# Attention over two sequences as one stream of sixteen heads, its weights in eight loads, and side steps of the scan at other items

## What was changed

Scan: the side steps move by an item or trade places. Expert stage: the one load of the attention weights ahead of chunk 4 becomes eight, beside chunks 8 to 15, and each split waits for its own. Attention: heads 0 to 15 of the two sequences go through one loop on every engine; K of the next sequence is projected after the transposes of head 5, V (into bank 5 rather than 0) after those of head 6, their high and low parts are made at the end of items 7 and 8, and the residual add of the first sequence stands at the end of item 9.

```diff
 scan, PE:   out projection of the block before   q == 9  ->  q == 10
             bc_proj                              q == 13 ->  q == 14
             dt_proj                              q == 17 ->  q == 18
 scan, ACT:  bc_high                              q == 17 ->  q == 18
             softplus_ln                          q == 24 ->  q == 25
             x_raw(i + 2, 0)                      q == 25 ->  q == 24
 scan, DVE:  bc_low                               q == 16 ->  q == 17
             dt_times_xc                          q == 27 ->  q == 28
             x_new (residual add)                 q == 11 ->  q == 12
 scan, POOL: g_lo                                 q in (7, 8) -> q in (6, 7)

@@ attention_high
-            act.wait_ge(a_in, 16)
+            act.wait_ge(a_in, 16 * (k + 1))
@@ moe_load, between the expert chunk and its row weights
+                if S is E1A and 8 <= ch < 8 + ATT_PARTS:
+                    part = slice((ch - 8) * (NA // ATT_PARTS), (ch - 7) * (NA // ATT_PARTS))
+                    sp.dma_start(a_raw[:, part], d["attn"][:, part]).then_inc(a_in, 16)
@@ sync
             start_phase(sp, 3)
-            sp.dma_start(a_raw[:, :], d["attn"]).then_inc(a_in, 16)

@@ att_pe
+            def heads():
+                for g in range(2 * HEADS):
+                    (i, h), last = (begin + g // HEADS, g % HEADS), g >= HEADS
+                    if g:
                         score(i, h)
-                        values(i, h - 1)
+                        values(begin + (g - 1) // HEADS, (g - 1) % HEADS)
                     if h < HEADS - 2:
                         q_proj(i, cut(i), h + 2)
-                    elif h == HEADS - 2 and not last:
-                        k_proj(i + 1, cut(i + 1))
                     elif not last:
-                        q_proj(i + 1, cut(i + 1), 0)
-                    if h >= 2:
-                        out_proj(i, h - 2)
+                        q_proj(i + 1, cut(i + 1), h + 2 - HEADS)
+                    if g >= 2:
+                        out_proj(begin + (g - 2) // HEADS, (g - 2) % HEADS)
                     turn(i, h)
-                if not last:
-                    v_proj(i + 1)
-                out_proj(i, HEADS - 2)
-                values(i, HEADS - 1)
-                if not last:
-                    q_proj(i + 1, cut(i + 1), 1)
-                    score(i + 1, 0)
-                out_proj(i, HEADS - 1)
+                    if h == HEADS - 3 and not last:
+                        k_proj(i + 1, cut(i + 1))
+                    if h == HEADS - 2 and not last:
+                        v_proj(i + 1)

@@ att_act, behind the three pt_hi of the head
                     if h < HEADS - 2:
                         q_high(i, h + 2)
-                    elif h == HEADS - 1 and not last:
+                    elif not last:
+                        q_high(i + 1, h + 2 - HEADS)
+                    if h == HEADS - 1 and not last:
                         k_high(i + 1)
-                        q_high(i + 1, 0)
+                    if h == 0 and last:
+                        v_high(i)

@@ att_pool, behind o_low of the head before
                     if h < HEADS - 2:
                         q_low(i, h + 2)
-                    elif h == HEADS - 1 and not last:
+                    elif not last:
+                        q_low(i + 1, h + 2 - HEADS)
+                    if h == HEADS - 1 and not last:
                         k_low(i + 1)
-                        q_low(i + 1, 0)
+                    if h == 0 and last:
+                        v_low(i)
```

More of the change, by code:

```diff
@@ L724, in scan_items @@
                     beside(i, q)
-            for q in range(12):
+            for q in range(13):
                 finish(NB - 1, q)
@@ L865, in ahead @@
                         z_proj(i + 1, q // 2, FREE_BANK)
-                    if q == 13:
+                    if q == 14:
                         pe.wait_ge(*M("sz_raw", 2 * i + 2))
@@ L869, in ahead @@
                         bc_proj(i + 1, FREE_BANK)
-                    if q == 17:
+                    if q == 18:
                         pe.wait_ge(*M("bc_lo", i + 2))
@@ L911, in finish @@
                     total(i, ITEMS - 1)
-                if q == 9:
+                if q == 10:
                     if i == NB - 1:
@@ L1050, in ahead @@
                         softplus_exp(i + 1)
-                    if q == 24:
+                    if q == 25:
                         softplus_ln(i + 1)
                 if i + 2 < NB:
-                    if q == 25:
+                    if q == 24:
                         x_raw(i + 2, 0, FREE_BANK)
@@ L1137, in ahead @@
                 if i + 1 < NB:
-                    if q == 16:
+                    if q == 17:
                         bc_low(i + 1, FREE_BANK)
@@ L1141, in ahead @@
                         softplus_end(i + 1)
-                    if q == 27:
+                    if q == 28:
                         dt_times_xc(i + 1)
@@ L1162, in finish @@
                         split_lo(dve, g_lo[:, m, :], m_y[:, m, :], g_hi[:, m, :]).then_inc(M["g_lo"], 1)
-                if q == 11:
+                if q == 12:
                     dve.wait_ge(*M("out", i + 1))
@@ L1199, in finish @@
                         pool.tensor_tensor(m_y[:, m, :], m_y[:, m, :], sz[:, i % 3, m, :], ALU.mult).then_inc(M["gated"], 1)
-                    if q in (7, 8):
-                        m = q - 7
+                    if q in (6, 7):
+                        m = q - 6
                         pool.wait_ge(*M("g_hi", 2 * i + m + 1))
@@ L1711, in att_pe_begin, with v_products @@
             mm3(pe, ps[:, 4, :], ah[:, k], al[:, k], xn_hi[:, blk], xn_lo[:, blk], True, True).then_inc(A["kp"], 1)
-            v_products(pe, begin, v)
+            v_products(pe, begin, v, 0)
             pe.wait_ge(*S("gated", TILES))
             mm3(pe, ps[:, 5, :], ah[:, q], al[:, q], xn_hi[:, blk], xn_lo[:, blk], True, True).then_inc(A["qp"], 1)
-        def v_products(pe, i, w):
+        def v_products(pe, i, w, bank):
             for t in range(4):
-                out = ps[:, 0, t * P:(t + 1) * P]
+                out = ps[:, bank, t * P:(t + 1) * P]
                 tt = slice(i * T + t * P, i * T + (t + 1) * P)
@@ L1728, in k_proj @@
             def k_proj(i, blk):
-                pe.wait_ge(*A("q32", 8 * i - 2))
+                pe.wait_ge(*A("q32", 8 * i))
                 pe.wait_ge(*L("xn_lo", i + 1))
@@ L1734, in v_proj @@
             def v_proj(i):
-                pe.wait_ge(*A("p", 32 * i - 3))
-                v_products(pe, i, slice(A_V, A_V + P))
+                pe.wait_ge(*A("q32", 8 * i + 1))
+                v_products(pe, i, slice(A_V, A_V + P), 5)
             def q_proj(i, blk, h):
@@ L1742, in q_proj @@
                     pe.wait_ge(*A("q32", 8 * i + h))
+                if h == 1:
+                    pe.wait_ge(*A("v32", i + 1))
                 w = slice(A_Q + h * P, A_Q + (h + 1) * P)
@@ L1749, in score @@
                     pe.wait_ge(*A("k_lo", i + 1))
+                if first:
                     pe.wait_ge(*A("v32", i + 1))
@@ L1798, in out_proj @@
                     .then_inc(A["y"], 1)
-            def heads(i, last):
-                for h in range(HEADS):
-                    if h:
+            def heads():
+                for g in range(2 * HEADS):
+                    (i, h), last = (begin + g // HEADS, g % HEADS), g >= HEADS
+                    if g:
                         score(i, h)
-                        values(i, h - 1)
+                        values(begin + (g - 1) // HEADS, (g - 1) % HEADS)
                     if h < HEADS - 2:
                         q_proj(i, cut(i), h + 2)
-                    elif h == HEADS - 2 and not last:
-                        k_proj(i + 1, cut(i + 1))
-                    elif not last:
-                        q_proj(i + 1, cut(i + 1), 0)
-                    if h >= 2:
-                        out_proj(i, h - 2)
-                    turn(i, h)
-                    if i == begin and h == 0:
-                        one_spread(pe, L, begin + 1, 7)
-                if not last:
-                    v_proj(i + 1)
-                out_proj(i, HEADS - 2)
-                values(i, HEADS - 1)
-                if not last:
-                    q_proj(i + 1, cut(i + 1), 1)
-                    score(i + 1, 0)
-                else:
-                    shared_gate_up(pe, then, 1 - half, 0)
-                out_proj(i, HEADS - 1)
-                if last:
-                    shared_gate_up(pe, then, 1 - half, 1)
+                    elif not last:
+                        q_proj(i + 1, cut(i + 1), h + 2 - HEADS)
+                    if g >= 2:
+                        out_proj(begin + (g - 2) // HEADS, (g - 2) % HEADS)
+                    turn(i, h)
+                    if g == 0:
+                        one_spread(pe, L, begin + 1, 7)
+                    if h == HEADS - 3 and not last:
```

(70 more changed lines are left out.)

## The computation

```python
x = x + 0.5 * _L0_ffn_ref(_layernorm(x), ...)    # 128 -> 512 -> 512 -> 512 -> 128
x = x + _L0_attn_ref(_layernorm(x), ...)         # a selective scan (Mamba)
x = x + 0.5 * _L0_ffn_ref(_layernorm(x), ...)
x = x + 0.5 * _L1_ffn_ref(_layernorm(x), ...)    # 64 experts, top 8, and shared experts
x = x + _L1_attn_ref(_layernorm(x), ...)         # causal attention, 8 query heads, one K and V
x = x + 0.5 * _L1_ffn_ref(_layernorm(x), ...)
```

```python
xc = silu(conv(x_ssm) + conv_b);  dt = softplus(dt_r @ dt_proj_w.T + dt_proj_b)
h = exp(dt * A) * h + dt * Bv * xc        # along the 512 tokens
y = sum over the states of h * Cv, + xc * D;   out = (y * silu(z)) @ out_proj_w.T
```

```python
q = x @ Wq + bq (8 heads of 128) + pe;  k = x @ Wk + bk + pe;  v = x @ Wv + bv
out = concat over heads(softmax(causal(q k.T / sqrt(128))) v) @ Wo
```

## Baseline

| | |
|---|---|
| median of 3 runs | 1692.12 us (1690.2 to 1692.4) |
| profiled execution: its own time | 1691.35 us |
| profiled execution: span | 1689.4 us, granted clock 0.983 |
| busy: PE / DVE / ACT / POOL | 94% / 72% / 63% / 60% |
| scan, 181 to 439 us: PE / DVE / ACT / POOL busy | 213.39 / 239.43 / 173.17 / 189.23 us of 258 |
| first attention, 822 to 951 us: the same | 121.41 / 93.62 / 94.90 / 51.32 us of 129 |
| chain of waits, 603.06 us on | a DMA piece of 10.92 us, expert weights |
| expert weight load, median from issue to landing, 176 loads | 3.9 us |
| TensorE's waits from 874 to 893 us (change of sequence) | 1.6 us, for the probabilities that VectorE normalises |

### Its profile

The page is one execution under the profiler, slowest core; times in us unless marked ns, Lnnn a source line. Parts: engine busy times, 40 slices in busy tenths (PEclk is TensorE's granted clock), DMA queues, the critical chain, the costliest instruction groups (busy, mean ns, idle before and its releaser), DMA issues.

```text
span 1689.4 us, 23738 instructions
## 1 busy us (share of the span) xinstructions
PE 1582.0 (94%) x7008; PEld 1206.8 (71%) x7008; DVE 1211.0 (72%) x2079; ACT 1061.7 (63%) x2103; POOL 1013.3 (60%) x976
## 2 busy tenths in 40 slices
PE   8999787788999979999899899998999999999998
PEld 6777443444577757877789677787986777878886
DVE  5555898899756746888678568876785588856665
ACT  4344867666443456676778666667786666666665
POOL 1100667767310058988434588884445788878887
PEclk9999899999999999999999999999999999999999
DMA  2000000000000065665100356651002566566663
GB/s 108 24 0 0 1 1 1 1 0 1 26 1 1 1 168 148 172 170 139 50 1 6 81 143 162 170 151 51 1 6 68 147 157 171 153 163 172 171 174 91
DMA packets 57829, 137.36 MB, mean 81 GB/s; under 512 B 10267, under 2 KB 33267, under 8 KB 57331
## 3 DMA queue, kind: packets, MB, share of 16 engines
q1 hardware_dynamic: 57715, 135.99, 31.1%
HBM read 133.86 MB, written 2.10 MB: 80 GB/s over the span
## 4 chain that ended last, share of the span: by engine, by line
PE 65%; POOL 8%; ACT 6%; issue 6%; DVE 2%; DMA 1%; POOLq 0%; PEldq 0%; SPq 0%; PEld 0%; ACTq 0%; DVEq 0%
PE ps L229 19%; PE ps L230 18%; PE ps L231 18%; POOL ln_c L1181 6%; PE ps L1775 2%; PE ps L1760 1%; PE ps L1761 1%; PE ps L1762 1%; PE ps L906 1%; DMA e_raw<-in_experts 1%; ACT e_hi L234 1%; PE ps L1763 1%; ACT e_s L1381 1%; PE ps L372 0%; ACT ln_t L1018 0%
## 5 line engine op out<-in xcount | busy, mean ns | idle before, releaser
L237 POOL TENSOR_TENSOR e_lo<-e_h,e_hi 128x512 fp32r<-128x512 f32 (+1 forms) x368 | 475.9, 1294 | 143.1 <-ACT e_hi L234 133.3
L1560 DVE TENSOR_TENSOR ps<-e_s,ps 128x512 f32<-128x512 f32 x352 | 244.8, 695 | 190.5 <-PE ps L231 141.4
L1381 ACT ACTIVATE e_s<-ps 128x512 f32<-128x512 f32 (+1 forms) x368 | 219.4, 597 | 235.9 <-PE ps L231 229.7
L229 PE MATMUL ps<-xn_hi,eh 128*128 128x512 f32 x704 | 285.3, 405 | 19.5 <-ACT e_s L1381 16.7
L230 PE MATMUL ps<-xn_lo,eh 128*128 128x512 f32 x704 | 281.0, 399 | 0.0
L231 PE MATMUL ps<-xn_hi,el 128*128 128x512 f32 x704 | 280.3, 398 | 0.0
L1565 DVE TENSOR_TENSOR e_h<-ps,rwb 128x512 f32<-128x512 f32 x352 | 243.4, 691 | 17.0 <-DMA rwb<-rw_rows 2.3
L234 ACT ACTIVATE e_hi<-e_h 128x512 fp32r<-128x512 f32 (+1 forms) x368 | 229.5, 624 | 5.8 <-DVE e_h L1565 3.5
L237 POOL TENSOR_TENSOR el<-e_raw,eh 128x128 fp32r<-128x128 f32 (+1 forms) x352 | 220.2, 626 | 17.6 <-ACT eh L1366 17.6
L1181 POOL TENSOR_TENSOR ln_c<-m_h,m_c 128x512 f32<-128x512 f32 x128 | 168.4, 1320 | 75.5 <-DVE m_h L1126 68.7
L229 PEld LDWEIGHTS ps<-xn_hi,eh 128*128 128x128 f32 x704 | 133.2, 189 | 66.0 <-ACT e_s L1381 12.7
(11 more groups left out here) (272 smaller groups left out, 3238.4 us busy)
## 6 DMA issues: line engine op xcount, KB each, us to landing
e_raw<-in_experts SPq DMA_DIRECT2D x176, 192.0 KB, 3.9
rwb<-rw_rows SPq DMA_DIRECT2D x64, 352.0 KB
rwb<-rw_rows SPq DMA_DIRECT2D x80, 256.0 KB
rwb<-rw_rows SPq DMA_DIRECT2D x32, 320.0 KB
rwb<-rw_rows SPq DMA_DIRECT2D x48, 192.0 KB
rwb<-rw_rows SPq DMA_DIRECT2D x32, 224.0 KB
rwb<-rw_rows SPq DMA_DIRECT2D x32, 160.0 KB
rwb<-rw_rows SPq DMA_DIRECT2D x80, 64.0 KB
```

The costliest lines, as they stand in the source:

```text
L229: pe.matmul(out, w_hi, x_hi, start=start, stop=False, skip_group_check=True)
L237: return eng.tensor_tensor(lo, full, hi.bitcast(F32), ALU.subtract)
L1381: act.activation(e_s[0:rows_, buf, :], ps[0:rows_, bank, :], ACT.Silu).then_inc(S["silu"], 1)
L1560: dve.tensor_tensor(ps[:, bank, :], e_s[:, buf, :], ps[:, 5, :], ALU.mult).then_inc(S["gated"], 1)
```

## Forecast, written ahead of the run

VectorE was taken to bound the scan, a DMA piece the first expert stage's start, TensorE attention. From 1692.1 us, 6 and 4.5 off and 8 on gave 1689.6, stated as 1689.5 us, range 1682 to 1696.5.

## Timing with the edit

The kernel needs nearly the same time, 0.26% less.

| | before | after |
|---|---|---|
| median of 20 runs | 1691.34 us | 1686.78 us |
| ratio | | 0.9974, 95% interval 0.9962 to 0.9986 |
| profiled execution: span | 1689.4 us | 1683.0 us |
| scan, first to last scan instruction | 257.4 us | 247.2 us |
| first split of expert weights to first turn of attention | 226.1 us | 221.7 us |

A turn is a head's transposes of the probabilities. The change makes the kernel 0.26% faster. It is a difference of larger terms: the scan and the load give 10.2 and 4.4 us back, the two attentions take 4.8 and 5.1 us. The rows from the scan on are each read from one profiled execution.

What follows compares the result with a forecast made beforehand.

Steps and rivals of the forecast that it cites:

- the range: Whole kernel: forecast time between 1682 and 1696.5 us, around 1689.5 us.
- the scan's term: Scan: VectorE sets the pace; shorter waits for out projection and convolution taps take 6 us off.
- the 0.2% that the chances were split at: Whole kernel: faster by over 0.2% 0.45, within 0.2% 0.37, slower by over 0.2% 0.18.
- VectorE's waits for the out projection: Scan: of 8.6 us waited, 4.9 us should nearly go, with low parts an item earlier and residual add an item later.
- those for the convolution taps: Scan: VectorE gets back about 2 of 4.4 us, since the taps' copy goes ahead of the logarithm.
- the tail: Scan, last block's tail: holds some 3.7 us of the out projection's 8.6 us wait and keeps its order.
- The load: Start of first expert stage: 1,152 KB of attention weights no longer just ahead of the expert chunk; 4.5 us off.
- the low part of the keys: Attention, change of sequence: the second sequence's first score waits for it on GpSimd; 4.1 us of new TensorE idle time.
- that of the values: Attention, a head after the keys' wait: the values need their low part, 1.6 us more waiting.
- an old wait saved: Attention, change of sequence: TensorE's 1.6 us wait for normalised probabilities goes.

## Review

### Why the prediction was right

Forecast were 1689.5 us and a gain of 2.6 us from three terms: 6 us off in the scan, 4.5 us off at the load of the attention weights, 8 us on in attention. Measured were 1686.78 us against 1691.34, a ratio of 0.9974 (0.9962 to 0.9986). The direction and the range held. Two of the three terms were too small, with opposite signs, and the scan's term rested on a wrong cause; that the sum came out within 2 us is partly luck. The measured gain is 0.26%, and its interval, 0.14 to 0.38%, lies on both sides of the 0.2% that the chances were split at.

**The scan: the term was mis-sized, and put down to the wrong step.** It was said that VectorE's waits for the out projection would give back 4.9 us, and those for the convolution taps 2 us, as ScalarE's copy of the taps now goes ahead of the softplus's logarithm. The scan fell by 10.2 us, from 257.4 to 247.2 us; the moves of the scan alone brought it to 248.8 us and the kernel to 0.9949 of the time before. This is the main cause of the gain, and most of it comes from the logarithm's new place, because ScalarE does the logarithm between two table loads (1.28 + 1.06 + 1.28 = 3.6 us). It stood behind an even item of the scan; there GpSimd and TensorE wait for the copy of C, which ScalarE makes at odd items and which both items of a pair need, and VectorE waits for TensorE. Behind an odd item the copy is already made: TensorE's wait for it fell from 3.1 to 1.4 us in two sequences and from 3.45 to 1.74 us in the third. VectorE's waits behind it, 2.78 + 0.33 + 1.61 + 0.33 + 2.25 = 7.3 us, went. With only the logarithm and the taps' copy exchanged the scan took 249.9 us; with the logarithm one item later and the copy at its old item, 252.0 us; with the copy early and the logarithm at its old item, 263.7 us and a slower kernel, at 1.0028, and VectorE's waits for the taps stayed at 2.74 us each. The prediction took VectorE's wait for the taps for a matter of the taps' copy; what the waits had in common, that of 2.25 us in a sequence without taps among them, was the logarithm ahead of them.

The out projection gave much less than said. VectorE's waits for it fell from 3.67 to 1.43 us and from 3.67 to 0.92 us, but 1.57 and 2.09 us of waiting for the spread of B stand right before it now, so that 1.3 us remain; with the moves of the scan alone the same four waits came to 7.2 us, 0.2 us less than before. The reading that 3.7 of its 8.6 us lay in the tail was wrong, too: the tail's wait was 1.21 us. The remaining waits again follow a table change of ScalarE behind an even item, that of the SiLUs at item 10, behind which TensorE waits 3.22 us for the copy of C. That change was not moved, so this reading is not tested.

With 7.3 us from the logarithm and 1.3 us from the out projection, about 1.4 of the 10.2 us are left: a wait of VectorE 21 us into the scan, 1.44 us before and none after. TensorE waited 2.53 and 2.55 us just ahead of it in the two traces, but went on at half its clock before and at full clock after. That is chance and no effect of the moves: the kernel with only the copy and the logarithm exchanged has a wait of 1.44 us there, and a kernel with all moves of the scan and its splits in attention made earlier one of 1.45 us.

**The load: right, though not tried alone.** Forecast was 4.5 us; the stretch from the first expert split to the first attention fell from 226.1 to 221.7 us. In the six kernels with the single load it took 226.0 to 227.4 us, in the two with eight loads 221.5 and 221.7 us. No kernel had this part of the change alone, and its effect on the whole time is not shown. The expert chunk behind it landed in 7.56 us where it took 10.92, and not in the usual 3.9; the row weights are still ahead of it in the queue, and that they are the reason is not tested.

**Attention: the mechanism right, the size too small.** Forecast were new waits of TensorE at the change of sequence (the seam), 4.1 us for the low part of the keys and 1.6 us for that of the values, and 1.6 us of an old wait saved, 4.1 us in all in each of two stages. The waits measured 3.8 and 1.5 us, within 0.3 us. But the stages became 4.8 and 5.1 us longer, the five heads around the seam by 6.1 and 5.1 us, and the attention alone made the kernel 1.004 of the time before (1.0023 to 1.0057). Missing in the sum was TensorE's clock: around 3.8 us without work it fell to half its rate in all four such places that were looked at, and the matmuls behind took some 3.4 us at that rate in three of them and 5.7 us in the fourth. At half rate that is, as an estimate, 1.7 and 2.9 us lost. Before, the seam had a wait of 1.4 us and the clock stayed full. That it is the place of the splits and not the form of one stream was shown by making both splits earlier in the item (high parts ahead of ScalarE's copy of the previous head's output, low parts ahead of that output's low part): the waits and the low clock at the seam are gone, the five heads around it take 37.2 us, against 38.6 before and 43.6 to 44.7 with the change, and the kernel 0.9894 of the time before (0.986 to 0.9928), 1672.24 us against 1689.34, in 4 runs.

Two errors of 4 us in the scan and 2 us in attention point to opposite sides, so the sum is nearer to the measured time than its terms. Within the scan, too, an error cancelled: the out projection, put at 4.9 us, gave at most 1.3, and the 2 us put down to the taps' copy were 7.3 us from the logarithm. None of this was foreseen.

Open is how the rest of the scan's gain divides between the out projection's move and that of the projections of B, C and dt: with all moves the scan took 247.2, 248.8 and 249.0 us in three traces, with the exchange alone 249.9 us, and the kernel before itself gave 257.4 us, and 260.4 us where only the attention was changed. These were not tried singly. Open is also how much of the scan's waits is the late copy of C and how much the low clock that came with it: where the clock was at half behind the logarithm, VectorE waited 2.78 us for the taps, and where it stayed full behind the same 3.1 us wait of TensorE, 1.61 us.

### What to carry to other kernels

Where several engines go through one list of items, a long step of one engine (a table change, a wide activation) belongs right behind the product that the others need next, and not right before it: the distance between two such products is what counts, not the engine's busy time. When a seam between two loops is closed, every operand that was prepared in the seam needs a new place in an item in front, early enough for each engine in its chain; otherwise the seam comes back as a wait. Price a wait of TensorE of a few us with the possibility of matmuls at half pace behind it: here behind 3.8 us it happened each time, at 1.7 to 2.9 us by the estimate above, and behind shorter waits in some executions and not in others. For the same reason a difference of 1 or 2 us in one stage of one trace is not yet a result.

### What the runs showed of the hardware

TensorE's granted clock around its waits, in windows (span of the window, busy us of PE, PEld, DVE, ACT and POOL, then granted clock, DMA share, GB/s). After the change, the seams of the first and the second attention:

```profile
865.50:866.00 0.50, 0.00 (x0) 0.00 (x0) 0.00 (x0) 0.00 (x0) 0.50 (x1) 0.50 0.00 0
866.00:871.50 5.50, 5.36 (x18) 4.91 (x19) 2.51 (x6) 1.53 (x5) 0.09 (x1) 0.50 0.00 0
...
1212.20:1213.00 0.80, 0.80 (x5) 0.66 (x5) 0.00 (x0) 0.00 (x0) 0.00 (x0) 1.00 0.00 0
1213.50:1216.50 3.00, 3.00 (x13) 2.90 (x13) 2.15 (x5) 1.47 (x5) 0.00 (x0) 0.50 0.00 0
```

Before, two sequences of the scan behind the logarithm, the second head of attention, and the seam:

```profile
227.00:230.00 3.00, 3.00 (x7) 2.24 (x8) 0.71 (x1) 3.00 (x6) 2.52 (x2) 0.50 0.03 5
296.40:300.00 3.60, 3.52 (x13) 2.21 (x13) 1.66 (x3) 3.40 (x6) 2.54 (x2) 1.00 0.00 0
...
831.00:834.00 3.00, 2.85 (x12) 2.64 (x12) 1.80 (x4) 2.05 (x5) 1.27 (x1) 0.50 0.01 3
874.00:885.00 11.00, 9.58 (x64) 8.46 (x63) 7.04 (x16) 7.02 (x17) 7.57 (x6) 1.00 0.00 1
```

Behind idle time of 3.8 us (attention) the clock was at its lower level, 1.2 GHz, though the engine was busy; behind the 1.4 us at the seam before it stayed at 2.4 GHz. The step does not coincide with the end of the wait: in the first attention the clock had fallen while TensorE still stood idle, which it did until 866.14; in the second, where work began at 1212.11, it was still full a microsecond later. Nor does the length of a wait alone decide. In the scan before, TensorE stood 3.10 us ahead of 226.99 and 3.09 us ahead of 296.35; the matmuls behind the first ran at half clock and those behind the second at full. A wait of 2.5 us, 18 us into the scan, did the same before and after (L838 spreads C; 0.79 us is the matmul at half clock, 0.50 us at full):

```profile
199.76 0.79 PE L838 MATMUL ps<-bc,sel_bc 128*128 128x512 f32 x1 [2.53 <-ACT m_c L1023]
```

```profile
200.91 0.50 PE L838 MATMUL ps<-bc,sel_bc 128*128 128x512 f32 x1 [2.55 <-ACT m_c L1023]
```

And in the second head of an attention stage, behind waits of 1.06 and 1.7 us, the clock was at half from 831 us before and full from 817.3 to 821 us after; from that head's transposes to the next's it is 8.73 us before and 7.33 us after.

The Trainium skill, "TensorE: Matmul & The Clock Gate", section "What's actually happening", says that the engine is throttled by default, that activity releases the throttle, and that there are just these two levels; by that rule a seam can cost more than its wait, and the traces agree for the seam of attention, with 0.50 at 866 to 871.5 us. The same seam took 13.48, 12.43 and 12.40 us from one head's transposes to the next's in different stages and kernels; the lower level covered some 5.7 us of work in the first and 3.4 us in the others, so about 1 us of it is chance.

A change of ScalarE's table took 1.28 us and nothing more: the exponential ended at 359.58, the load ran from 359.60 to 360.88 and the logarithm began at 360.90. The Trainium skill, "ScalarE: Activation LUTs", section "What ACT_TABLE_LOAD costs", gives 1283 ns for the load and another 1380 ns to drain, 2.66 us in all; this case's traces show the first and not the second, and the measurement decides: two loads and the logarithm were 3.6 us here.
